# A two-layer graph network: source rows gathered by blocks of edges instead of by windows in three places, and ScalarE instead of VectorE makes the one-hots of the layer-0 scores

### Which function is being tuned?

```python
x: (3125, 256), 50000 edges (src, dst) sorted by dst, edge_attr: (50000, 3)
# layer 0, graph attention with 8 heads of 32
h = (x @ W.T).reshape(n, H, D)
alpha = einsum(h[src], a_src) + einsum(h[dst], a_dst)
enc = relu(edge_attr @ edge_W.T + edge_b).reshape(-1, H, D)
alpha = alpha + sum(enc * h[dst], axis=-1)
alpha = where(alpha >= 0, alpha, 0.2 * alpha)
attn = segment softmax of alpha over dst
out = segment_sum(h[src] * attn[..., None], dst, n)
# + linear attention over the nodes, then a mixture of 8 experts
# layer 1: two GAT convolutions (4 heads of 128, then 1 head of 256):
e = leaky_relu(a_src[src] + a_dst[dst]); alpha = segment softmax of e over dst
out = segment_sum(h[src] * alpha, dst, n)
# + linear attention, then a mixture of 32 experts
```

### What does the change do?

- Gathers of `score0` and `sum_h1` (and those of the stages ahead of it that fill its stored rows) go by block: a new list `src_block` holds the sources of the 196 blocks. It is made at the start of stage `mix0` from a load, four transposes and two copies, and GpSimd's first gather there waits for it. VectorE also writes, for each window, the number of its block plus one and its slot in a ring into unused partitions of `window`.
- In `score0` 98 pairs of blocks are gathered, 26 of them in `mix0` as before and 72 (before: 84) in the stage. DMAs instead of ScalarE take the score terms out of them. ScalarE reads for each window the number of its block, waits until that block is known, and copies its terms into one more column of `prod`, so that VectorE's sum adds them; the last windows' terms go to `deferred` and are added at the end.
- ScalarE makes the one-hots of `score0`, as max(0, 1 - |partition - index|) in two passes of 512 columns, two groups ahead; VectorE's comparison is gone.
- `sum0` loads its rows at an address that SyncE reads from `window`.
- `sum_h1` gets a function of its own, `aggregate_blocks`: the blocks go to a ring of 37 slots, and VectorE writes the weighted rows to 5 buffers of their own, at a slot that it reads from `window`. Of 196 blocks 59 are stored ahead of time (52 of them in the scores, 7 in the softmax; before 58 and 8 of 66), 137 are gathered in the stage. Its one-hots, matmuls and additions are those of `aggregate`.
- The buffers `arena_a`, `xn` and `xn_t` become parts of one buffer, `wide`.

```diff
@@ -58,7 +58,10 @@
 J1 = 20
 STAGED = [w for w in range(W) if w % 10 in (2, 5, 8)]
 FIRST = {H1: 16, 1: 0}
-EARLY = {H1: 56, 1: 58}
+EARLY = {H1: 56, 1: 52}
+STAGED_BLOCKS = [b for b in range(NB) if b % 10 in (2, 5, 8)]
+RING = 37
+AT_SLOT, AT_COUNT = 32, 64
...
+            pool.iota(index, [[1, W]], base=0, channel_multiplier=0, allow_small_or_imprecise_dtypes=True).then_inc(s_index, 1)
+            pool.wait_ge(s_listed, 1)
...
+            pe.wait_ge(s_cast, 1)
+            for c in range(2):
+                for k in range(SUB):
+                    ins = pe.transpose(ps_m[:, 0, (c * SUB + k) * HB:(c * SUB + k + 1) * HB], block_f[:, c, k * P:(k + 1) * P], K.ident[0:HB, 0:HB])
+            ins.then_inc(s_cols, 1)
...
+            dve.wait_ge(s_block, 16)
+            dve.tensor_copy(block_f, block_i.bitcast(I32)).then_inc(s_cast, 1)
+            dve.wait_ge(s_cols, 1)
+            dve.tensor_copy(K.src_block[:, :].rearrange("e (c p k) -> e c p k", c=2, k=SUB),
+                            ps_m[:, 0, 0:NB * SUB].rearrange("e (c k p) -> e c p k", c=2, k=SUB)).then_inc(s_listed, 1)
...
+            step(dve.scalar_tensor_tensor(K.window[AT_SLOT:AT_SLOT + 32, :], laps[AT_SLOT:AT_SLOT + 32], -float(RING), index[AT_SLOT:AT_SLOT + 32], ALU.mult, ALU.add))
...
@@ -909,9 +941,12 @@
         al = K.al[:, 0:WS * H].rearrange("p (s h) -> p s h", h=H)
         near = near_parts(K)[0]
         flat = K.xn[:, :, :].rearrange("p t d -> p (t d)")
-        al2 = flat[:, 0:WS * H].rearrange("p (s h) -> p s h", h=H)
-        enc = flat[:, WS * H:WS * H + U2 * SUB * ROW0].rearrange("p (u n) -> p u n", u=U2)
-        prod = flat[:, WS * H + U2 * SUB * ROW0:WS * H + 2 * U2 * SUB * ROW0].rearrange("p (u n) -> p u n", u=U2)
+        at = (1 + NB) * SUB * H
+        of_block = flat[:, 0:at].rearrange("p (b n) -> p b n", b=1 + NB)
+        enc = flat[:, at:at + U2 * SUB * ROW0].rearrange("p (u n) -> p u n", u=U2)
+        at += U2 * SUB * ROW0
+        wide = SUB * H * (DH0 + 2)
+        prod = flat[:, at:at + U2 * wide].rearrange("p (u k r) -> p u k r", u=U2, r=DH0 + 2)
...
+        pairs = NB // 2
+        late = pairs - EARLY0
+        homes = early_terms(K)
+        s_home, s_known, s_src, s_late = (st.sem(n) for n in ("home", "known", "src", "late"))
+        BEHIND = 2
+        unit = st.sbuf("unit", [P, 1])
+        s_away = st.sem("away")
 
         def due(g):
-            return max(0, g) * late // groups
+            return min(late, max(0, g) * late // (groups - 9))
+
+        def known_by(g):
+            return G * (EARLY0 + due(g - 1) - BEHIND)
+
+        at += U2 * wide
+        joined = next(w for w in range(0, W, G) if w + G > known_by(w // G))
+        deferred = flat[:, at:at + (W - joined) * SUB * H].rearrange("p (w n) -> p w n", n=SUB * H)
...
             def keep(n):
                 g, q = EARLY0 + n, n % QR
                 sp.wait_ge(s_gath[q], gathered[q] + 16 * GS * (n // QR + 1))
-                sp.dma_start(K.edge_h0[g * GS * P:(g + 1) * GS * P, :].rearrange("(k p) r -> p k r", p=P),
+                sp.dma_start(of_block[:, 1 + g * G:1 + (g + 1) * G, :].rearrange("p b n -> p (b n)").rearrange("p (k h) -> p k h", h=H),
+                             rows[:, q, :, ROW0:ROW0 + H]).then_inc(s_kept[q], 16)
+                sp.dma_start(K.edge_h0[EB + g * GS * P:EB + (g + 1) * GS * P, :].rearrange("(k p) r -> p k r", p=P),
                              rows[:, q, :, 0:ROW0]).then_inc(s_kept[q], 16)
-
+                if n >= BEHIND:
+                    known(n - BEHIND)
+
+            def known(n):
+                sp.wait_ge(s_kept[n % QR], 32 * (n // QR + 1))
+                sp.sem_inc(s_known, G)
+
+            sp.sem_inc(s_known, EARLY0 * G)
...
@@ -972,11 +1027,10 @@
             for n in range(late):
                 g, q = EARLY0 + n, n % QR
                 if n >= QR:
-                    pool.wait_ge(s_copied, n - QR + 1)
-                    pool.wait_ge(s_kept[q], 16 * (n // QR))
+                    pool.wait_ge(s_kept[q], 32 * (n // QR))
                 for k in range(GS):
                     pool.indirect_dma_start(rows[:, q, k, :], None, K.table0[:, :],
-                                            bass.IndirectOffsetOnAxis(ap=K.src_col[:, g * GS + k:g * GS + k + 1], axis=0)).then_inc(s_gath[q], 16)
+                                            bass.IndirectOffsetOnAxis(ap=K.src_block[:, g * GS + k:g * GS + k + 1], axis=0)).then_inc(s_gath[q], 16)
...
@@ -1008,62 +1062,73 @@
                     act.wait_ge(s_en, w + 1)
                     act.activation(enc[:, m, :].rearrange("p (k r) -> p k r", r=DH0 + 1)[:, :, 0:DH0],
                                    ps_en[:, m, :].rearrange("p (k d) -> p k d", d=DH0), ACT.Relu).then_inc(s_enc, 1)
-
-            def sources(n):
-                g, q = EARLY0 + n, n % QR
-                act.wait_ge(s_gath[q], gathered[q] + 16 * GS * (n // QR + 1))
-                act.activation(al2[:, g * GS:(g + 1) * GS, :], rows[:, q, :, ROW0:ROW0 + H], ACT.Copy).then_inc(s_copied, 1)
-
+                    act.wait_ge(s_red, w + 1)
+                    act.activation(prod[:, m, :, DH0 + 1], terms_of(w) if w < joined else of_block[:, 0, :], ACT.Copy).then_inc(s_src, 1)
+
+            def terms_of(w):
+                count = act.value_load(K.window[AT_COUNT:AT_COUNT + 1, w:w + 1], min_val=1, max_val=NB)
+                act.wait_ge(s_known, count)
+                return of_block[:, count, :]
+
+            here = SUB * H
+            for home in homes:
+                end = here + home.shape[1]
+                act.activation(flat[:, here:end], home, ACT.Copy).then_inc(s_home, 1)
+                here = end
+            act.wait_ge(s_home, 1 + len(homes))
+            def one_hot(g):
+                q = g % Q
+                act.wait_ge(s_load[q], 32 * (g // Q + 1))
+                act.activation(rel[:, q, :], rel[:, q, :], ACT.Abs, bias=K.iota_part[:, 0:1], scale=-1.0).then_inc(s_away, 1)
+                act.wait_ge(s_hd, G * g + G)
+                act.wait_ge(s_away, g + 1)
+                act.activation(hot[:, q, :], rel[:, q, :], ACT.Relu, bias=unit[:, 0:1], scale=-1.0).then_inc(s_hot, 1)
+
+            act.wait_ge(s_one, 1)
+            one_hot(0)
+            one_hot(1)
+            w = joined
             for g in range(groups):
+                if g + 2 < groups:
+                    one_hot(g + 2)
                 encode(g // Q, g % Q)
-                for n in range(due(g - LATE), due(g - LATE + 1)):
-                    sources(n)
-            for n in range(due(groups - LATE), late):
-                sources(n)
+                while w < W and joined <= w < known_by(g) and w < G * g:
+                    act.activation(deferred[:, w - joined, :], terms_of(w), ACT.Copy).then_inc(s_late, 1)
+                    w += 1
+            for w in range(w, W):
+                act.activation(deferred[:, w - joined, :], terms_of(w), ACT.Copy).then_inc(s_late, 1)
 
         @block.vector
         def _(dve):
-            def one_hot(i, q):
-                g = i * Q + q
-                dve.wait_ge(s_load[q], 32 * (i + 1))
-                dve.wait_ge(s_hd, G * g + G)
-                dve.tensor_scalar(hot[:, q, :], rel[:, q, :], K.iota_part[:, 0:1], None, ALU.is_equal).then_inc(s_hot, 1)
-
             def scores(i, q, m):
                 w = (i * Q + q) * G + m
                 dve.wait_ge(s_hd, w + 1 + G * Q)
                 dve.wait_ge(s_enc, w + 1)
                 dve.wait_ge(s_red, w + 1)
-                dve.tensor_tensor(prod[:, m, :].rearrange("p (s d) -> p s d", s=SUB), enc[:, m, :].rearrange("p (s d) -> p s d", s=SUB),
-                                  ps_hd[:, m, :, 0:ROW0], ALU.mult).then_inc(s_prod, 1)
+                dve.tensor_tensor(prod[:, m, :, 0:DH0 + 1].rearrange("p (s h) r -> p s h r", s=SUB), enc[:, m, :].rearrange("p (s h r) -> p s h r", s=SUB, h=H),
+                                  ps_hd[:, m, :, 0:ROW0].rearrange("p s (h r) -> p s h r", h=H), ALU.mult).then_inc(s_prod, 1)
                 dve.wait_ge(s_prod, w + 1 + U2)
-                dve.tensor_reduce(al[:, bass.ds(w * SUB, SUB), :], prod[:, m, :].rearrange("p (s h r) -> p s h r", s=SUB, h=H),
+                dve.wait_ge(s_src, w + 1)
+                dve.tensor_reduce(al[:, bass.ds(w * SUB, SUB), :].rearrange("p s h -> p (s h)"), prod[:, m, :, :],
                                   AX, ALU.add).then_inc(s_red, 1)
 
-            def turn(i, tail=False):
+            def turn(i):
                 for q in range(Q):
-                    if q + 2 < Q:
-                        one_hot(i, q + 2)
-                    elif not tail:
-                        one_hot(i + 1, q + 2 - Q)
                     for m in range(G):
                         scores(i, q, m)
 
+            dve.memset(of_block[:, 0, :], 0.0).then_inc(s_home, 1)
+            dve.memset(unit[:, :], 1.0)
             dve.sem_inc(s_prod, U2)
             dve.sem_inc(s_red, U2)
```

(170 more changed lines are left out.)

32 lines of the change are left out of this document (17 added, 15 removed).

### What does the profiler show before the change?

How to read it: one execution, slowest core, us unless ns; L and a number is a source line. 1 busy time by engine, 2 the same in 40 slices (tenths; PEclk the granted TensorE clock), 3 DMA queues, 4 the chain that set the end, 5 groups by cost and what they waited for, 6 DMA issues and landing times. The chain is left out here.

```text
span 3666.7 us, 49670 instructions
## 1 busy us (share of the span) xinstructions
PE 2334.8 (64%) x10992; PEld 1563.3 (43%) x10993; DVE 2044.3 (56%) x3849; ACT 1236.5 (34%) x3616; POOL 1751.9 (48%) x1802
## 2 busy tenths in 40 slices
PE   3615666665998389765663888986126466666394
PEld 3212322234555355534552767775015344445242
DVE  6664655568778443252675767775128455456222
ACT  3222222223775222152003565654000455554010
POOL 1775555550655201124527777763640666661313
PEclk9756766667999599987775999998556677776555
DMA  4666666663886278626966787865863544441344
GB/s 149 195 178 184 200 199 192 196 203 125 229 217 184 97 255 273 211 94 234 394 230 200 239 243 243 250 213 145 245 180 89 137 127 127 127 126 28 102 153 133
DMA packets 456711, 673.21 MB, mean 184 GB/s; under 512 B 67154, under 2 KB 333836, under 8 KB 456001
## 3 DMA queue, kind: packets, MB, share of 16 engines
q1 hardware_dynamic: 334017, 357.96, 32.3%
q0 software_dynamic: 87248, 263.43, 24.7%
q10 hardware_dynamic: 35296, 50.06, 3.8%
HBM read 494.85 MB, written 177.80 MB: 183 GB/s over the span
## 5 line engine op out<-in xcount | busy, mean ns | idle before, releaser
L1532 POOL DMA_INDIRECT xn<-table,src_col x572 | 623.0, 1089 | 261.5 <-issue 153.1
L1573 PE MATMUL sum_h_ps<-xn,sum_h_hot 128*128 128x261 f32 (+1 forms) x1936 | 558.5, 441 | 230.1 <-issue 101.5
L1573 PEld LDWEIGHTS sum_h_ps<-xn,sum_h_hot 128*128 128x128 f32 x1936 | 408.8, 219 | 372.3 <-issue 176.6
L1092 POOL DMA_INDIRECT arena_a<-table,src_col x264 | 266.6, 1010 | 415.9 <-issue 342.6
L978 POOL DMA_INDIRECT arena_b<-table,src_col x336 | 318.7, 948 | 249.1 <-ACT xn L1015 152.3
L1596 DVE TENSOR_TENSOR arena_a<-arena_a,sum_h_ps 128x522 f32 (+1 forms) x440 | 246.8, 561 | 303.6 <-issue 121.6
L1009 ACT ACTIVATE xn<-score_ps_en 128x512 f32<-128x512 f32 x220 | 131.3, 598 | 436.4 <-PE score_ps_en L995 201.3
L1587 DVE TENSOR_TENSOR xn<-xn,al 128x514 f32<-128x514 f32 (+1 forms) x352 | 243.1, 691 | 60.4 <-issue 29.5
L999 PE MATMUL score_ps_hd<-arena_a,score_hot 128*128 x1320 | 270.0, 362 | 0.0
L1037 DVE TENSOR_TENSOR xn<-xn,score_ps_hd 128x528 f32<-128x528 f32 x220 | 153.9, 700 | 202.1 <-remote 169.9
L995 PE MATMUL score_ps_en<-enc_rows,score_attr 30*128 30x256 bf16 x440 | 113.3, 350 | 239.7 <-DVE xn L1037 164.4
(11 more groups left out here) (516 smaller groups left out, 4634.6 us busy)
## 6 DMA issues: line engine op xcount, KB each, us to landing
xn<-edge_h SPq DMA_DIRECT2D x220, 264.0 KB, 3.2
edge_h<-arena_b SPq DMA_DIRECT2D x84, 528.0 KB
arena_b<-kept SPq DMA_DIRECT2D x66, 516.0 KB
xn_t<-edge_rows SPq DMA_DIRECT2D x110, 256.0 KB, 4.6
score_h_hot<-hots SPq DMA_DIRECT2D x220, 128.0 KB
kept<-arena_a ACTq DMA_DIRECT2D x40, 516.0 KB
xn<-kept SPq DMA_DIRECT2D x66, 257.0 KB
arena_a<-in_f_w SPq DMA_DIRECT2D x16, 1024.0 KB, 8.6
```

What stands on the lines that cost most here:

```text
L1092: pool.indirect_dma_start(rows[:, q, s, :], None, table, bass.IndirectOffsetOnAxis(ap=K.src_col[:, w * SUB + s:w * SUB + s + 1], axis=0)). ...
L1532: pool.indirect_dma_start(rows[w][:, s, 0:RW], None, table, bass.IndirectOffsetOnAxis(ap=K.src_col[:, w * SUB + s:w * SUB + s + 1], axis=0 ...
L1573: ins = pe.matmul(ps[:, u, b, 0:part], lhsT=hot[:, w % QH, s, :], rhs=rows[w][:, s, b * part:(b + 1) * part], start=(s == 0), stop=(s == S ...
```

### How fast was the old version?

| | us |
|---|---|
| median of 3 runs | 3653.74 |
| lowest, highest | 3651.79, 3672.84 |
| profiled execution, its own time | 3668.18 |
| its span in the profile | 3666.7 |

### What was expected?

The prediction took gathers and scores holding each other up to bound the layer-0 scores, and gathers nearly alone the second convolution's sum. 3654 - 60 - 55 + 8 gave about 3547; it predicted 3550 us, range 3465 to 3650.

### What happened to the run time?

Slower: a run takes 9.6% more time than it did.

The kernel became slower: 4006.27 us median against 3653.73 us of the kernel before on the same chip, a ratio of 1.096 with a 95% interval of 1.092 to 1.100. The profiled execution's span went from 3666.7 to 3987.4 us, 320.7 us more.

| stretch | before us | after us | difference |
|---|---|---|---|
| start of the program to the scores of layer 0 | 272.7 | 282.2 | +9.5 |
| scores of layer 0 (`score0`) | 565.0 | 628.9 | +63.9 |
| from there to the softmax's first matmul | 12.2 | 26.1 | +13.9 |
| sum of layer 0 (`sum0`) | 268.3 | 288.1 | +19.8 |
| second convolution's sum (`sum_h1`) | 460.0 | 722.8 | +262.8 |

What follows compares the result with a forecast made beforehand.

Steps and rivals of the forecast that it cites:

- the new register reads of the second convolution's sum: Second convolution's sum: two register reads per window add to VectorE's 225 us, which stay below the gathers' 345; no price given.
- Both gains that the sum counted on: The two savings in the forecast total: 60 us in the layer-0 scores, 55 us in the second convolution's sum.
- The gain of fewer gathers in the sum: Second convolution's sum: 274 gathers for 308, about 345 us, and 37 slots ending slot waits; 55 us off.
- The layer-0 scores: Layer-0 scores: 72 pairs released by stores, no longer by ScalarE; some 60 us less, between 0 and 130.
- the reading of the remote waits: Layer-0 scores: VectorE and ScalarE idle 170 and 140 us because gathers and scores hold up each other.
- ScalarE's one-hots: Layer-0 scores: two passes of 512 columns, some 0.6 us each; ScalarE from 141 to about 300 us, still fitting.
- the 40 us of one-hots taken off VectorE: Layer-0 scores: VectorE loses 40 us of one-hots and falls to 295 us busy.
- The layer-0 sum: Sum of layer 0: said to be left as it is, with no term in the forecast total.
- The side costs: Before the scores: the list of blocks delays the first gathers and VectorE's start, about 8 us back.
- The other way: Whole kernel: strongest way to a slower result, about 3745 us; slower by over 1% had chance 0.11.
- ScalarE's full queue: Layer-0 scores, slow case: in-order ScalarE's waits stop TensorE too; 3.0 us a window, scores grow by 86 us.
- the register reads would eat the gain of the sum: Second convolution's sum, slow case: register reads cancel its 55 us gain, within a total of about 3745 us.

### Why was the prediction wrong?

The prediction was 3550 us, with a range of 3465 to 3650, and faster; the kernel took 4006.27 us, 9.6% more than before. The step that failed most is that the new register reads of the second convolution's sum were put at nothing, because VectorE's busy time would stay below that of the gathers: they cost some 261 us. Both gains that the sum counted on failed to come as well.

**The main cause: register reads in VectorE's sequencer.** In the second convolution's sum each window now reads three values from memory into registers of VectorE (a slot, a block count, a tile), where it read one. The prediction said that VectorE's 225 us "grow by two register reads per window but stay below" the gathers and gave them no price. With the slot and count written into the program as constants, and the loop written out, the stage fell from 723 to 462 us; with one read more per window and the loop kept it rose to 889 us, 0.755 us for each. The busy times of the profile leave them out, as register instructions don't count as busy. They show as 355.5 us of "issue", idle time with no releaser, ahead of one instruction, and in the view of a source line as loads with medians of 313 to 524 ns, with their register operations and check of bounds around. The sequencer's records follow one upon the other, and the vector instruction behind a read starts only when the read is done; one read beside 0.7 us of vector work was nearly hidden before, and three of 0.8 to 0.9 us beside 1.12 us can't be. The Trainium skill, page "DMA: Bandwidth & Descriptors", section "Latency and other measured facts", gives a floor of about 600 ns for such a load; the trace's own records of it are shorter (268 ns on SyncE, 304 ns on VectorE before), while a whole read, 0.755 us measured, is longer.

**The gain of fewer gathers in the sum.** The prediction took 55 us off, since 274 gathers at 1.25 us are 345 us and 37 slots end the waits for slots. With the two reads out of the way the stage took 462 us, where it took 460 before: nothing of the 55 us came. GpSimd was no longer the limit (it waited 66 us for VectorE to free slots), but VectorE's additions stood idle 235 us, 186 before, 143 of them in waits called remote: they end with a semaphore that the profile sees rise with no instruction ending then, here one of TensorE's matmuls. Nor had the stage been as purely bound by gathers as that sum assumed: its 308 gathers, with the idle time called issue between them, were 389 us of 460, not 390 of 440: the stage was taken to end at 3285 us of the span, and its last matmul ended at 3326.

**The layer-0 scores.** The prediction took 60 us off, as releasing the gather buffers by stores instead of by ScalarE's copies would untie gathers and scores. The stage went from 565 to 629 us. The step that failed is the reading of the remote waits (170 us ahead of VectorE's product) as gathers and scores waiting for each other. They are late results of TensorE that come with the gathers: with the stage's gathers left out and all its arithmetic kept it took 357 us and none of these waits was left. With the release by stores, GpSimd waits less often and longer (31 waits of 228 us in place of 50 of 152), so that the gathers come in longer bunches, and the remote waits grew to 220 us. Spread by one more wait per gather, they were 170 us again and the stage 575 us; the whole went from 1.096 to 1.077 of the time before. As the stage took 609 to 629 us in runs that left it alone, the bunching makes up 34 to 54 us of it, most of the loss.

**The deferred terms.** Another 14 us were lost between the scores and the softmax. ScalarE there still reads registers and copies the last windows' terms, 28 copies at 0.66 us each, and VectorE's addition waits 16.4 us for them. The prediction had no term for this.

**ScalarE's one-hots, after which the change is named.** That ScalarE would be busy about 300 us was right (308), though a pass of 512 columns took 0.71 to 0.72 us and not 0.6. It fits under the stage, as predicted, and it moves nothing: with the one-hots back on VectorE the kernel took 1.094 (1.090 to 1.098) of the time before. Nor did the 40 us of one-hots taken off VectorE help.

**The layer-0 sum.** "Left as it is" was wrong: SyncE now reads the address of each window's rows, and its loop came to 1.29 us per window in the trace (a load of 268 ns, some 0.7 us with all that goes with it, and 0.38 us for issuing the load of the rows). The stage took 1.22 us per window before, and SyncE then waited 125.9 us for TensorE; after, it waits for nothing. The stage went from 268 to 288 us. No run took this read alone away, so that this is argued from SyncE's records and not shown.

**The side costs.** The later start of the scores, put at 8 us, was 9.5.

**The other way.** The prediction's slow case, 3745 us, named ScalarE's full queue and, beside it, that the register reads would eat the gain of the sum. The second was the right place with a fifth of its size. The scores did grow by 64 us, near the 86 of that case, but not through ScalarE's queue: lightening it by the one-hots changed nothing.

What stays open: why TensorE's results come late while gathers run, and which part of a gather's path does it. The runs show that it goes with the gathers and their bunching, not the mechanism. Some 49 us that other stages gained, 18 of them in the second convolution's scores, were not tested.

### What carries over to other kernels?

- A value read from memory into a register is work of the engine's sequencer, invisible among busy times: count the reads per turn of the loop, price them by a run or by the sequencer's rows in the view of their source line, and compare the sum with the shortest turn (here 3 reads of about 0.8 us against 1.2 us).
- Idle time called "issue" ahead of one instruction, with its inputs long there, asks for that view before anything else is blamed.
- Before an engine is relieved, find out what the long waits of a stage really wait for. Taking work away from it gains nothing where a halt elsewhere sets the time, and a producer that is set free may bunch its transfers and make the halts longer.

### What did the runs show of the hardware that was not expected?

- One more register read per window cost 0.755 us of the second convolution's sum; the load alone was recorded with medians of 304 to 313 ns in some places and 521 to 524 in others, and the runs don't tell why.
- TensorE's results come late while gathers run: leaving the gathers out took a stage of 629 us to 357 us, and spreading the same gathers took it to 575 us. In the changed kernel VectorE's product had 42 gaps of over 3 us ahead of it, 273 us together, in which the gathers' packets landed at 114 GB/s; in the rest of the stage they landed at 24 GB/s.
- TensorE's granted clock in the second convolution's sum was 0.50 (its 1.2 GHz level all the time) while it waited for VectorE in each window, and 0.76 in the same work without two of the reads. It was not what held the stage: TensorE was idle 283 us there at the lower level.
